# Reordering the setup of an attention and feed-forward kernel: load order, sort, rotary keys and weight products

### What is the reference?

```python
kv_c = kv @ W_kvc;  q_c = layernorm(x) @ W_dq
q_nope, q_rope = q_c @ W_uq, rope(q_c @ W_qr)
k_nope, v, k_rope = kv_c @ W_uk, kv_c @ W_uv, rope(kv_c @ W_kr)
scores = (q_nope . k_nope + q_rope . k_rope) / sqrt(128 + 64)      # 16 heads
good = (k_ids <= seg) & (k_ids >= seg - 8)
x = x + softmax(where(good, scores, -1e30)) @ v @ W_o
xn = layernorm(x)
x = x + bit_linear(silu(bit_linear(xn, gate)) * bit_linear(xn, val), out)
```

### Which lines change?

The loads go out in the order context, W_uv, W_o in four parts, W_dq, W_qr, W_uk, W_uq; the rotary tables come after the first two contexts. Twelve of the sixteen rank instructions move from VectorE to ScalarE (as sums of signs), and the sort no longer alternates with the rotary keys, whose last addition goes to GpSimd. The scales are computed in three groups, W_uv with W_o first. The sixteen output products move ahead of the branch, through three PSUM banks, interleaved with the squares, the first q projection and query products 0 and 1; products 2 and 3 follow, and their stores lie inside tile 0. GpSimd gathers the rows of tiles 2 to 15 after the rotary weights.

```diff
-SCALE_STEPS = 7
+SCALE_STEPS = (6, 14, 21)
...
-        uqk_banks = ((ps_qa, ps_qb), (ps_s[0], ps_s[1]))
-        vo_banks = (ps_s[0], ps_s[1], ps_pt, ps_out)
+        uqk_banks = ((ps_qa, ps_qb), (ps_s[0], ps_qb), (ps_pt, ps_out), (ps_ol, ps_out))
+        vo_banks = (ps_s[1], ps_pt, ps_out)
+        kr_banks = ((ps_qb, ps_s[1]), (ps_pt, ps_out))
...
+
+            def context(b):
+                sp.dma_start(ctx_sb[:, b, :, :], ctxT[b].rearrange("(k p) n -> p k n", p=P)).then_inc(S[f"ctx_ld{b}"], 16)
+
+            context(0)
+            context(1)
             sp.dma_start(pr_all[:, 0, :], cosn).then_inc(S["const_ld"], 16)
             sp.dma_start(pr_all[:, 1, :], sinn).then_inc(S["const_ld"], 16)
-            sp.dma_start(wkvc_sb[:, :, :], wkvc.rearrange("(k p) n -> p k n", p=P)).then_inc(S["kvw_ld"], 16)
-            sp.dma_start(kr_sb[:, 0:2, :], kr).then_inc(S["kvw_ld"], 16)
-
-            def context(b):
-                sp.dma_start(ctx_sb[:, b, :, :], ctxT[b].rearrange("(k p) n -> p k n", p=P)).then_inc(S[f"ctx_ld{b}"], 16)
-
-            context(0)
-            context(1)
-            sp.dma_start(uqT_sb, uqT.rearrange("(h p) n -> p h n", p=P)).then_inc(S["uw_ld"], 16)
-            sp.dma_start(ukT_sb, ukT.rearrange("(h p) n -> p h n", p=P)).then_inc(S["uw_ld"], 16)
             context(2)
-            sp.dma_start(wdq_sb[:, :, :], wdq.rearrange("(k p) n -> p k n", p=P)).then_inc(S["qw_ld"], 16)
-            sp.dma_start(qr_in[:, :], qr).then_inc(S["qw_ld"], 16)
             context(3)
-            sp.dma_start(uvT_sb, uvT.rearrange("(h p) n -> p h n", p=P)).then_inc(S["vow_ld"], 16)
-            sp.dma_start(wo_sb, wo.rearrange("(h p) n -> p h n", p=P)).then_inc(S["vow_ld"], 16)
+            sp.dma_start(uvT_sb, uvT.rearrange("(h p) n -> p h n", p=P)).then_inc(S["uv_ld"], 16)
+            for r in range(4):
+                heads = slice(4 * r, 4 * r + 4)
+                sp.dma_start(wo_sb[:, heads, :], wo.rearrange("(h p) n -> p h n", p=P)[:, heads, :]).then_inc(S[f"wo_ld{r}"], 16)
+            sp.dma_start(wdq_sb[:, :, :], wdq.rearrange("(k p) n -> p k n", p=P)).then_inc(S["wdq_ld"], 16)
+            sp.dma_start(qr_in[:, :], qr).then_inc(S["qr_ld"], 16)
+            sp.dma_start(ukT_sb, ukT.rearrange("(h p) n -> p h n", p=P)).then_inc(S["uk_ld"], 16)
+            sp.dma_start(uqT_sb, uqT.rearrange("(h p) n -> p h n", p=P)).then_inc(S["uq_ld"], 16)
 
...
+            def rotary_keys(b):
+
                 pe.wait_ge(S["kv_ev"], b + 1)
-                wait(pe, S["kr_mul"], 2 * b)
-                nc.tensor.matmul(ps_s[1][:, :], kr_sb[:, 0, :], kv_cT[:, b * LK:(b + 1) * LK], start=True, stop=True)
-                nc.tensor.matmul(ps_pt[:, :], kr_sb[:, 1, :], kv_cT[:, b * LK:(b + 1) * LK],
-                                 start=True, stop=True).then_inc(S["kr_ps"], 1)
+                wait(pe, S["kr_mul"], 2 * (b - 1))
+                for n in range(2):
+                    mm = nc.tensor.matmul(kr_banks[b % 2][n][:, :], kr_sb[:, n, :], kv_cT[:, b * LK:(b + 1) * LK],
+                                          start=True, stop=True)
+                mm.then_inc(S["kr_ps"], 1)
...
+            def output_products(heads):
+
+                for h in heads:
+                    pe.wait_ge(S[f"wo_ld{h // 4}"], 16)
+                    wait(pe, S["vo_ev"], h - 2)
+                    nc.tensor.matmul(vo_banks[h % 3][:, :], uvT_sb[:, h, :], wo_sb[:, h, :],
+                                     start=True, stop=True).then_inc(S["vo_ps"], 1)
...
+            pe.wait_ge(S["kvw_ld"], 32)
+            latent_keys(0)
+            latent_keys(1)
+            sorted_rows(0)
+            sorted_rows(1)
+            latent_keys(2)
+            sorted_rows(2)
+            sorted_rows(3)
+            rotary_keys(0)
+            edges()
+            rotary_keys(1)
+            latent_keys(3)
+            rotary_keys(2)
+            turn_x(0)
+            rotary_keys(3)
+            totals(0, slice(0, 1))
+            pe.wait_ge(S["uv_ld"], 16)
+            pe.wait_ge(S["kr_mul"], 2 * BATCH)
+            output_products(range(0, 5))
+            pe.wait_ge(S["wdq_ld"], 16)
+            latent_q(0)
+            totals(1, slice(2, 5))
+            output_products(range(5, 7))
+            pe.wait_ge(S["uk_ld"], 16)
+            pe.wait_ge(S["uq_ld"], 16)
             query_product(0)
-            totals(0, slice(1, 5))
...
+            output_products(range(7, 9))
             query_product(1)
+            output_products(range(9, 10))
+            totals(2, slice(1, 2))
+            output_products(range(10, H))
+            pe.wait_ge(S["vo_ev"], H)
             query_product(2)
-            turn_x(0)
+            pe.wait_ge(S["flag_ready"], 1)
+            pe.wait_ge(S["scale_step"], SCALE_STEPS[1] + 1)
             query_product(3)
-            pe.wait_ge(S["qw_ld"], 32)
-            latent_q(0)
-            totals(1, slice(0, 1))
...
+                        if first and u == 1:
+                            pe.wait_ge(S["uqk_ev"], 2 * NG)
...
+            ranked = [0]
+
+            def ranks(b):
+
+                for q in range(1, 4):
+                    t = 4 * b + q
+                    if ranked[0] > 1:
+                        act.wait_ge(S["rank_done"], ranked[0] - 1)
+                    nc.scalar.activation(psplit[:, ranked[0] % 2, :], key_r[:, b * LQ:(b + 1) * LQ], ACT.Sign, bias=key_c[:, t:t + 1],
+                                         scale=-1.0, accum_out=rank[:, t:t + 1]).then_inc(S["rank_done"], 1)
+                    ranked[0] += 1
...
+            act.wait_ge(S["sort_step"], 4)
+            ranks(0)
+            ranks(1)
+            keys_copy(0)
+            ranks(2)
+            keys_copy(1)
+            ranks(3)
+            act.wait_ge(S["rank_done"], 3 * BATCH)
+            act.wait_ge(S["zeros"], 1)
+            act.wait_ge(S["uv_ld"], 16)
+            square(uv_in, 0, 0)
+            keys_copy(2)
+            act.wait_ge(S["wo_ld0"], 16)
+            square(wo_in, 1, 0, (0,))
+            act.wait_ge(S["kv_ev"], 2)
+            square(kv_cT[:, :], 0, 4, (0,))
+            act.wait_ge(S["wo_ld1"], 16)
+            square(wo_in, 1, 0, (2048,))
+            keys_copy(3)
+            act.wait_ge(S["wo_ld2"], 16)
+            square(wo_in, 1, 0, (4096,))
+            act.wait_ge(S["kv_ev"], BATCH)
+            square(kv_cT[:, :], 0, 4, (1024,))
+            act.wait_ge(S["wo_ld3"], 16)
+            square(wo_in, 1, 0, (6144,))
+            xT_out(0)
+
+            act.wait_ge(S["scale_step"], SCALE_STEPS[0])
+            act.wait_ge(S["kv_ps"], BATCH)
+            output_products_high(range(0, 1))
+            act.wait_ge(S["wdq_ld"], 16)
+            square(wdq_in, 0, 3)
+            output_products_high(range(1, 2))
+            act.wait_ge(S["qr_ld"], 16)
+            square(qr_in[:, :], 0, 2, (0,))
+            output_products_high(range(2, 3))
+            square(qr_in[:, :], 0, 2, (1024,))
+            output_products_high(range(3, 4))
+            act.wait_ge(S["uk_ld"], 16)
+            square(uk_in, 1, 1, (0,))
+            output_products_high(range(4, 5))
+            square(uk_in, 1, 1, (1024,))
+            output_products_high(range(5, 6))
+            act.wait_ge(S["scale_step"], SCALE_STEPS[1])
...
+            output_products_high(range(6, 7))
+            act.wait_ge(S["uq_ld"], 16)
+            square(stf, 0, 1, (0,))
+            output_products_high(range(7, 8))
+            square(stf, 0, 1, (1024,))
+            output_products_high(range(8, 11))
+            act.wait_ge(S["qr_hi"], 2)
+            nc.scalar.copy(qr2h[64:P, 0:4, :], qr2h[0:64, 0:4, :])
+            nc.scalar.copy(qr2h[0:64, 4:8, :], qr2h[64:P, 4:8, :]).then_inc(S["qr_twin"], 1)
+            output_products_high(range(11, 13))
+            act.wait_ge(S["scale_step"], SCALE_STEPS[2])
+            query_product_high(0)
+            output_products_high(range(13, 15))
+            query_product_high(1)
+            output_products_high(range(15, H))
...
+                        if first and u == 0:
+                            query_product_high(2)
+                            query_product_high(3)
...
+            def rotary_keys_sum(b):
+
+                kb = slice(b * LK, (b + 1) * LK)
+                pool.wait_ge(S["kr_mul"], 2 * b + 2)
+                nc.gpsimd.tensor_tensor(kropeT[:, kb], kropeT[:, kb], kr_part[b % 2], ALU.add).then_inc(S["kr_ready"], 1)
+
+            def rotary_weights_high():
+
+                pool.wait_ge(S["scale_step"], SCALE_STEPS[1])
+                nc.gpsimd.tensor_scalar(qr1[:, 0, :, :], qr_in[:, 0:1024].rearrange("p (h n) -> p h n", n=P), up[:, 2:3], None,
+                                        ALU.mult).then_inc(S["qr_hi"], 1)
+                for c in (0, 4):
+                    ins = nc.gpsimd.tensor_scalar(qr2h[:, c:c + 4, :], qr_in[:, 1024:1536].rearrange("p (h n) -> p h n", n=P), up[:, 2:3], None,
+                                                  ALU.mult)
```

(123 more changed lines are left out.)

133 lines of the change are left out of this document (29 added, 104 removed).

### Where does the old version spend its time?

One profiled execution on the slowest core, in us unless ns is written; L12 is line 12 of the kernel. 1 busy time (PEld: TensorE's weight loads), 2 busy tenths in 40 slices (PEclk: granted clock), 3 DMA queues, 4 the chain that ended last, 5 costly groups with the idle time before them and its releaser, 6 DMA issues.

```text
span 818.4 us, 17637 instructions
## 1 busy us (share of the span) xinstructions
PE 761.4 (93%) x6042; PEld 505.5 (62%) x6042; DVE 494.9 (60%) x1276; ACT 530.7 (65%) x1208; POOL 218.4 (27%) x377
## 2 busy tenths in 40 slices
PE   4866899999999999899999999999879999999995
PEld 1344477787787777677777777787534444444442
DVE  6665755556555556556556555565638777777762
ACT  0655676676666666587787777787826566666562
POOL 2062033223123133132232232222212233233331
PEclk9986999999999999999999999999999999999999
DMA  9964010210211211202202202202000000000000
GB/s 311 367 203 163 1 65 28 78 54 36 77 40 49 77 29 60 77 11 83 77 6 83 77 6 83 77 7 78 14 1 14 14 26 26 13 26 13 26 26 26
DMA packets 21841, 51.73 MB, mean 63 GB/s; under 512 B 4144, under 2 KB 7344, under 8 KB 21680
## 3 DMA queue, kind: packets, MB, share of 16 engines
q1 hardware_dynamic: 18480, 40.84, 14.1%
q0 software_dynamic: 3328, 10.49, 4.0%
HBM read 47.08 MB, written 4.19 MB: 63 GB/s over the span
## 4 chain that ended last, share of the span: by engine, by line
PE 87%; DVE 4%; issue 2%; POOL 2%; SPq 2%; ACT 1%; DMA 1%; DVEq 0%; POOLq 0%; ACTq 0%
PE bank L510 20%; PE bank L590 13%; PE bank L478 7%; PE bank L608 6%; PE bank L480 6%; PE bank L449 5%; PE bank L499 5%; PE bank L384 4%; PE bank L488 4%; PE bank L458 3%; PE bank L451 2%; PE bank L450 2%; PE bank L423 2%; PE bank L599 2%; PE bank L585 1%
## 5 line engine op out<-in xcount | busy, mean ns | idle before, releaser
L510 PE MATMUL bank<-vo,win 128*128 128x512 f16 x768 | 178.0, 382 | 2.4 <-DVE win L1267 2.4
L960 POOL TENSOR_TENSOR qrt<-tA,tB 128x256 f32<-128x256 f32 x64 | 46.4, 725 | 382.5 <-DVE tB L1260 382.5
L510 PEld LDWEIGHTS bank<-vo,win 128*128 128x128 f16 x768 | 75.2, 98 | 95.2 <-DVE win L1267 3.4
L1279 DVE TENSOR_TENSOR psplit<-pr_all,psplit 128x384 f16<-128x384 f32 x64 | 35.8, 559 | 139.5 <-ACT psplit L760 139.5
L590 PE MATMUL bank<-tern,xnT 128*128 128x512 bf16 x512 | 116.1, 380 | 0.0
L748 ACT COPY pt_sb<-bank 96x1024 f16<-96x1024 f16 x64 | 64.4, 1007 | 65.7 <-PE bank L488 65.5
L786 ACT ACTIVATE pr_all<-bank,nm 128x96 f32<-128x96 f32 x256 | 82.9, 335 | 3.7 <-DVE nm L1292 3.6
L590 PEld LDWEIGHTS bank<-tern,xnT 128*128 128x128 bf16 x512 | 47.5, 98 | 60.1 <-issue 7.2
L478 PEld LDWEIGHTS bank<-win,ql 128*128 128x128 f32 x512 | 73.8, 191 | 5.5
L449 PE MATMUL bank<-qcs,projw 128*128 128x128 f16 x768 | 74.9, 220 | 0.2
L478 PE MATMUL bank<-win,ql 128*128 128x96 f32 x512 | 74.4, 268 | 0.0
(11 more groups left out here) (212 smaller groups left out, 1588.3 us busy)
## 6 DMA issues: line engine op xcount, KB each, us to landing
stage<-in_gate SPq DMA_DIRECT2D x16, 512.0 KB, 3.5
stage<-in_val SPq DMA_DIRECT2D x16, 512.0 KB, 4.4
stage<-in_outw SPq DMA_DIRECT2D x16, 512.0 KB, 5.2
vo<-in_ctxT SPq DMA_DIRECT2D x4, 1024.0 KB, 10.1
tern<-in_wo SPq DMA_DIRECT2D x1, 4096.0 KB, 24.7
stage<-in_uqT SPq DMA_DIRECT2D x1, 1536.0 KB, 13.9
x_all<-in_itok SPq DMA_DIRECT2D x1, 1024.0 KB, 4.4
win<-in_qr SPq DMA_DIRECT2D x1, 768.0 KB, 8.6
```

Of the source, the lines that this page charges most:

```text
L510: mm = nc.tensor.matmul(ps_out[:, :], ol[u % 2][:, q, j, :], vo[:, h, w, :], start=(h + w + q == 0), stop=(h == H - 1 and w == 1))
```

### How long did it take before?

| | before |
|---|---|
| median of 3 runs | 821.42 us (820.38 to 822.82) |
| profiled execution, its time | 820.23 us |
| its span | 818.4 us |
| TensorE busy | 761.4 us (93%) |
| VectorE, ScalarE, GpSimd busy | 494.9, 530.7, 218.4 us |
| chain that ended last, TensorE's share | 87% |

### What happened to the run time?

Run time went up by 0.62%.

The changed kernel takes 826.76 us (median of 5 runs, 826.36 to 827.59); beside it the kernel before takes 821.42 us (5 runs, 820.38 to 823.29). The ratio is 1.0062 with a 95% interval of 1.0045 to 1.0079: slower by about 5 us.

The account below looks back on a forecast made before the run. After 97 us of setup a TensorE-bound loop stays unchanged, so the start of tile 0's first scores counts: near 80 us, 16 us earlier, less 3 to 4 us in tile 0, net gain about 13 us: 808 us, between 800 and 815.

Parts of the forecast that it names:

- The sort, freed from the rotary keys and the later loads, gives the first normalised tile much earlier: Setup: the sort ended late behind rotary keys and context loads, first normalised tile at 58.9 us; the change removes this.
- The first output product near 41 us: Setup: some 11 MB of weights land near 36 us; squares and scales put the first output product near 41 us.
- From there ScalarE is the fullest engine, 27 us, so the products end at 68 us: Output products: ScalarE's stores, squares and copies take about 27 us, until 68 us; VectorE's work fits under it.
- Then query products 2 and 3, 4 us: Behind the last low part of the output products: query products 2 and 3 take 4 us.
- The branch, 2.8 us: After query products 2 and 3, ahead of tile 0's projection: the branch adds 2.8 us of issue time.
- Evicting query products 2 and 3 inside tile 0 gives 3 to 4 us back: Tile 0: storing query products 2 and 3 there loses about 3 to 4 us of the earlier start.
- GpSimd's gathers, just in time at 72 us: Setup, GpSimd: fourteen deferred gathers, 1.3 us each with the gap, end near 72 us, just in time.
- The rival: serialised products, 823 us: Output products: banks, ordered squares and scale waits serialise them, 41 us from 41 us; about 823 us; no separate chance given.

### Why was the prediction wrong?

It foretold 808 us, a gain of 13; the change cost 5. The main cause: query products 2 and 3 now stand alone on the path behind the last output-product store, with TensorE idle for 5.0 us ahead of them, and take 10.8 us there at the lower clock. With these two products put among the output products again, and the PSUM banks shared out for that, the kernel took 820.72 us, 6 us less than the change.

Before, product 2 ran from 50.8 to 53.9 us, in time in which TensorE had to wait for the normalised tile anyway. Product 3 stood on the chain even then, ahead of the first latent q, from 60.6 to 65.7 us and at half clock. These are rows of the kernel before, first of its chain, then of its window from 60 to 65 us (the 0.50 is the granted clock):

```profile
60.57 0.43 PE bank L364 x2
...
65.04 0.62 PE bank L366 x2
```

```profile
60.00:65.00 5.00, 5.00 (x18) 3.11 (x16) 4.51 (x8) 1.74 (x3) 3.85 (x4) 0.50 0.61 175
```

The projection of tile 0 and its mask stood between the two blocks of output products, so that the first scores followed the last output-product store at once (96.7 us). After, that store is 17.8 us earlier (78.9 us), but 16.5 us of work stand behind it: query products 2 and 3 for 10.8 us, then the projection, rotation and window mask for 5.7. Only 1.3 us are left of the gain. Tile 0 then takes 7.3 us longer, with the stores of those two products in it and the low clock, and the rest of the kernel 1.4 us, with another fall of the clock halfway.

The steps, one by one:

- *The sort, freed from the rotary keys and the later loads, gives the first normalised tile much earlier.* Right: 36.4 us for 58.9.
- *The first output product near 41 us.* It came at 47.3. W_o was there (ScalarE squared its last part from 36.1 us on); VectorE was not ready: it was at work almost without a break from 33.6 to 47.2 us with statistics, four squares of W_o, rotary keys and the scales, while ScalarE stood idle for 11.2 us ahead of its first store. With two of the squares moved to ScalarE the first product came at 44.2 and the kernel took 823.5 us.
- *From there ScalarE is the fullest engine, 27 us, so the products end at 68 us.* They ended at 78.9, in 31.6 us, of which ScalarE was busy for 24.1. Adding up the fullest engine was the wrong rule. With ScalarE's squares of three weights moved out of this stretch the last store stayed at 78.8 us and the time at 826.2. The end is set by VectorE's queue behind the last group of scales, where low parts of several products follow one another from 68.5 us on.
- *Then query products 2 and 3, 4 us.* This is the step that failed: 10.8 us. Two of them take 6 us even at full clock: the products 0 and 1 of the changed kernel took 3.0 us each at granted clock 1.00. And TensorE had waited 5.0 us for the last store and was granted 0.50, the 1.2 GHz level, for the whole of both. With small matmuls in that wait they took 6.3 us at the 2.4 GHz level, so 4.5 us are the clock. The trace of the kernel before held the warning: product 3, behind a wait of 5.5 us, took 5.1 us at 0.50 there. The Trainium skill, "TensorE: Matmul & The Clock Gate", Part 1, says that the throttled state is the default and that activity releases it; the trace agrees (0.50 after the wait, 1.00 when it is filled).
- *The branch, 2.8 us.* Absent from the chain of the change: without the branch it takes 827.6 us, the same. Its gap ran under the slow query products. It comes out as soon as these are mended: with products, squares and stores rearranged, the gap was 6.17 us and the kernel took 818.4 us; with the branch also left out, 0.46 us and 812.1. So the fastest kernel that was tried comes within about 4 us of the foreseen 808, but it has another order and no branch.
- *Evicting query products 2 and 3 inside tile 0 gives 3 to 4 us back.* They cost 7.3, by two causes: the stores stand between tile 0's own copies on ScalarE and VectorE, and the clock is low. With only the stores taken out, tile 0 took 18.1 us in place of 23.8; in a rearranged kernel it took 18.1 without them and 16.5, as before the change, with TensorE also kept at work. By these rows 5.7 us are the stores and 1.6 the clock. The split is not firm: with the branch left out, tile 0 took 21.5 us with the stores in it and 19.5 without.
- *GpSimd's gathers, just in time at 72 us.* They ended at 82, and nothing waited for them.
- *The rival: serialised products, 823 us.* That lies within 0.3% of the kernel before, which was given 5 in 100; slower than that, as it came, was given 3. Its end of the products (82 us) is nearer to the truth than the forecast's 68, and its 823 nearer to the time. Its reason holds in part: the chain passes through the scales, but sixteen full round trips of 2.5 us do not appear in it. It also lacked the clock.

The sum of the misses ahead of the scores, from the 79.6 us to which the forecast's terms add up, to 95.4: 6.3 (first product) + 3.8 (the products) + 6.8 (query products) + 1.7 (projection to mask) - 2.8 (branch) = 15.8 us.

What beats both kernels: query products 2 and 3 among the output products, two squares of W_o on ScalarE, the stores ahead of tile 0, the mask ahead of the rotation, and the first feed-forward loads put off until the second latent q. It took 815.8 us, ratio 0.9942 (0.992 to 0.9964), and keeps both paths of the branch.

Open: why the clock fell near 350 us. TensorE waits there for the same two things, 1.7 and 0.7 us, in both kernels, and was granted 1.00 in one and 0.58 in the other. Open also what fills the branch's gap. The trace names transfers of instructions in it, which are gone when the branch is; that the engines wait for them is argued, not shown.

### What carries over to other kernels?

When a reorder starts something earlier, follow each piece that it moves to its new place and ask what waits for it there: here one store came 17.8 us earlier, and 16.5 us of work stood behind it that had stood elsewhere, part of it in a wait. Look up what the piece took before, and at which clock. Do not time a stage by the sum of its fullest engine when each item passes through three engines and a few shared banks; follow the queue of the engine that takes the last step. And behind a wait of TensorE (5.0 us here) price the work at both clock levels; a run with idle-time matmuls tells the two apart.

### What did the runs show of the hardware that was not expected?

- **The branch is no fixed cost.** The gap behind it was 2.8 us in the kernel before (beside 9 GB/s), 6.17 in a rearranged kernel in which 338 GB/s were moved between 80 and 85 us, 2.85 in the same kernel with those loads put off, 4.6 beside the weight loads, and unseen behind 10.8 us of slow query products. Other work ahead of it does not always hide it: with 24 more matmuls in front, 4.25 us of it still stood behind them, beside 6 GB/s; what makes the difference was not tried. The Trainium skill, "Runtime: NRT & Kernel Launch", Instruction fetch mechanics, says that a taken branch out of the window already loaded "forces a DMA fetch of the target page before execution can continue"; the runs agree (0.46 us without the branch), and add that other transfers lengthen it. The trace has queues for instructions; in the kernel with the gap of 6.17 us they moved, from 78 to 92 us (queue, kind: packets, MB, share of the 16 engines):

```profile
q14 instruction: 4, 0.03, 0.6%
q8 instruction: 1, 0.02, 0.4%
```

With the branch left out, these queues moved nothing from 70 to 86 us, though the engines passed the same place at 82 us.
- **VectorE and GpSimd hold each other up.** In the kernel after, a square of W_o on VectorE (two f32 inputs) and the addition that ends a batch's rotary keys on GpSimd took turns. The timeline (start us, us, engine, line):

```profile
38.04 1.21 DVE L1275 SCALAR_TENSOR_TENSOR x_all<-tern 128x1024 f16<-128x1024 f32 x1
39.29 2.17 DVE L1275 SCALAR_TENSOR_TENSOR x_all<-tern 128x1024 f16<-128x1024 f32 x1
42.70 1.22 DVE L1275 SCALAR_TENSOR_TENSOR x_all<-tern 128x1024 f16<-128x1024 f32 x1
```

```profile
38.20 2.18 POOL L1020 TENSOR_TENSOR kropeT<-kropeT,win 128x512 f32<-128x512 f32 x1 [1.93 <-DVE win L1198]
42.87 2.17 POOL L1020 TENSOR_TENSOR kropeT<-kropeT,pt_sb 128x512 f32<-128x512 f32 x1 [2.49 <-DVE pt_sb L1198]
47.32 1.26 POOL L1020 TENSOR_TENSOR kropeT<-kropeT,win 128x512 f32<-128x512 f32 x1 [2.28 <-DVE win L1198]
```

The addition takes 1.26 us by itself, and 2.17 where it began during a square; the square takes 1.22 us, and 2.17 where it began during an addition. So each, by these rows, waits for the other to end: 38.20 us plus the 1.05 that the square still ran plus 1.26 gives 40.5, and the addition ended at 40.38. The Trainium skill, "SBUF — State Buffer", Who interferes with whom, says that a VectorE instruction with two SBUF inputs contends with a GpSimd one that reads SBUF; the rows agree. It lengthened the stretch ahead of the first output product by about 1 us.
